# Cells of edges padded to 64 slots instead of 128, in a four-layer graph network kernel

**Profile.** One profiled execution on the slowest core, in us unless ns is written; L12 is line 12 of the kernel. 1 busy time (PEld: TensorE's weight loads), 2 busy tenths in 40 slices (PEclk: granted clock), 3 DMA queues, 4 the chain that ended last, 5 costly groups with the idle time before them and its releaser, 6 DMA issues. The chain is left out here.

```text
span 8304.2 us, 164353 instructions
## 1 busy us (share of the span) xinstructions
PE 6105.0 (74%) x41195; PEld 4171.2 (50%) x41196; DVE 4942.5 (60%) x13987; ACT 2654.1 (32%) x5743; POOL 1320.4 (16%) x1232
## 2 busy tenths in 40 slices
PE   1454554277767677666997799688888999899996
PEld 1333333144456454422775699466663333377775
DVE  6555555455542666676113344555558999877776
ACT  2100000144450566500774000366660000044443
POOL 0677777200000233300000000000000000000000
PEclk9999999855567899898998899677778999999998
DMA  1000000100020122100334200111110000022221
GB/s 70 2 3 3 3 3 3 40 3 3 3 96 2 52 72 73 61 6 20 94 94 104 45 2 2 58 56 57 57 57 5 2 2 2 14 56 55 55 55 34
DMA packets 258954, 295.47 MB, mean 36 GB/s; under 512 B 53888, under 2 KB 250872, under 8 KB 257073
## 3 DMA queue, kind: packets, MB, share of 16 engines
q1 hardware_dynamic: 231308, 285.63, 11.5%
q0 software_dynamic: 27520, 8.06, 1.5%
HBM read 159.65 MB, written 132.97 MB: 35 GB/s over the span
## 5 line engine op out<-in xcount | busy, mean ns | idle before, releaser
L1365 DVE TENSOR_REDUCE gat_max_group_top<-gat_max_ps_m 125x1 f32<-125x512 f32 x1880 | 1186.8, 803 | 122.5 <-PE gat_max_ps_m L1339 110.3
L501 POOL DMA_INDIRECT slots<-place_stage,place_stage_i x825 | 983.9, 1193 | 360.1 <-issue 357.5
L1337 PE MATMUL gat_max_ps_m<-gat_max_marks,g_axis 128*125 128x512 bf16 x1880 | 818.5, 435 | 126.8 <-DVE gat_max_group_top L1365 84.3
L1095 ACT ACTIVATE gat_score_hot<-gat_score_ps_apart 125x512 bf16<-125x512 f32 x1504 | 815.0, 598 | 275.6 <-PE gat_score_ps_apart L1088 275.4
L1804 PE MATMUL gat_sum_ps_y<-gat_sum_y,gat_sum_oh 128*125 128x260 f32 x3008 | 746.5, 391 | 56.5 <-issue 55.1
L1337 PEld LDWEIGHTS gat_max_ps_m<-gat_max_marks,g_axis 128*125 128x125 bf16 x1880 | 251.0, 133 | 926.3 <-DVE gat_max_group_top L1365 923.9
L1881 DVE TENSOR_TENSOR gat_sum_y<-gat_sum_z,gat_sum_y 128x256 f32<-128x256 f32 x1504 | 569.6, 420 | 230.4 <-ACT gat_sum_y L1847 230.4
L764 DVE TENSOR_TENSOR first_counts<-first_counts,build_blk 125x125 f32 x1504 | 430.8, 286 | 340.5 <-PE build_blk L732 136.7
L1088 PE MATMUL gat_score_ps_apart<-gat_score_marks,g_axis 128*125 128x512 bf16 x1504 | 582.6, 463 | 43.8 <-DMA gat_score_marks<-marks 38.3
L1804 PEld LDWEIGHTS gat_sum_ps_y<-gat_sum_y,gat_sum_oh 128*125 128x125 f32 x3008 | 535.2, 188 | 156.3 <-issue 83.1
L1023 PE MATMUL prop_acc<-prop_parts,second_counts 125*125 125x192 bf16 x6250 | 532.1, 249 | 87.8 <-DMA second_counts<-countsd 65.4
(11 more groups left out here) (400 smaller groups left out, 10709.6 us busy)
## 6 DMA issues: line engine op xcount, KB each, us to landing
stash_h<-gat_score_z SPq DMA_DIRECT2D x376, 136.0 KB, 1.7
gat_sum_z<-stash_h SPq DMA_DIRECT2D x376, 136.0 KB, 2.1
stash<-gat_score_z SPq DMA_DIRECT2D x376, 132.0 KB, 1.7
gat_sum_z<-stash SPq DMA_DIRECT2D x376, 132.0 KB, 2.1
countsd<-first_counts SPq DMA_DIRECT2D x1, 17089.8 KB
second_counts<-countsd SPq DMA_DIRECT2D x1, 17089.8 KB
slots<-place_stage,place_stage_i POOLq DMA_INDIRECT x825, 2.6
sort_attrs<-in_edge_attr_dram SPq DMA_DIRECT2D x1, 6445.3 KB
```

Of the source, the lines that this page charges most:

```text
L501: pool.indirect_dma_start(out=rows, out_offset=bass.IndirectOffsetOnAxis(stage_i[:, half, t:t + 1], 0), in_=stage[:, half, t, :], in_offse ...
L1095: act.activation(self.hot[s][k % HOT][:, :], self.ps[s][:, :], ACT.Relu).then_inc(self.ready, 1)
L1337: pe.matmul(bank[:, :], g.axis[:, 1, 1, :], marks.group(k // GH, k % GH), start=True, stop=False)
L1365: v.tensor_reduce(group_top[b][:, h:h + 1], ps_m[(k * H + h) % 8][:, :], AX_X, ALU.max).then_inc(reduced, 1)
```

**Starting point.**

- time, median of 3 runs: 8311.95 us (8302.35 to 8316.75)
- profiled execution: 8305.96 us, span 8304.2 us
- busy: TensorE 6105.0 us (74%), VectorE 4942.5 (60%), ScalarE 2654.1 (32%), GpSimd 1320.4 (16%)
- mean granted TensorE clock: 0.878 of full
- scatter, L501: 825 indirect DMAs, 983.9 us, and 357.5 us of issue between them, on GpSimd
- sort ahead of the scatter: 26 table loads in the counting 33.4 us, scans L296 44.7 us, base pass L314 21.8 us

**Reference program.**

```python
h = jnp.maximum(_layernorm(x, axis=-1), 0.0)
a_edge = jnp.einsum('ehc,hc->eh', ew, att_edge)
alpha = a_src_n[src2] + a_dst_n[dst2] + a_edge
alpha = jnp.where(alpha >= 0, alpha, 0.2 * alpha)
amax = jax.ops.segment_max(alpha, dst2, num_segments=n)
ae = jnp.exp(alpha - amax[dst2])
denom = jax.ops.segment_sum(ae, dst2, num_segments=n)
msg = xw[src2] * (ae / denom[dst2])[:, :, None]
agg = jax.ops.segment_sum(msg, dst2, num_segments=n)
```

**Change tried.** Cells are padded to units of 64 slots, two units to a tile, so 1,216 tiles and 304 groups hold all edges. A tile can now hold edges of two source chunks (of one destination chunk). In the score passes each tile gathers its source rows by two matmuls, one for each half, with one-hot rows that are zero in the other half; in the block counts each half of a tile gives its own product, added to its own cell, with two buffers of products instead of four. The chunk numbers are read for each group (8 units) instead of for each four groups. In the single-head score pass the distances have two buffers. Some matmuls take the new `axis_full`, in which the 120 rows that were zero hold +1 and -1 in equal number. In the sort, TensorE also totals each cell while counting, the scans start at the cell's base, a first activation stands ahead of the counting loop, and the map is made in three places between the placements.

```diff
-NI = 94
+NI = 76
+UNIT = P // 2
+UT = P // UNIT
+SPREAD = P + UNIT
...
 # sort, count
+                                pe.matmul(whole[:, :], oh_d[k][:, t, :], oh_s[k][:, t, :],
+                                          start=first and k == 0 and t == 0, stop=last and k == 1 and t == GT - 1)
                                 mm = pe.matmul(cnt[k][:, t * CH:(t + 1) * CH], oh_d[k][:, t, :], oh_s[k][:, t, :],
                                                start=True, stop=True)
...
+                    act.activation(spark[:, :], g.iota_part[:, :], ACT.Copy)
                     with act.Fori(0, n_iter) as i:
...
 # sort, prefix
+                    done(v.tensor_scalar(pre[:, :, 0], base[:, :], float(UNIT), None, ALU.mult))
                     for cs in range(CH):
                         last = v.tensor_tensor_scan(pre[:, cs, :], pre[:, cs, :], pre[:, cs, :], 0.0,
                                                     ALU.add, ALU.bypass)
...
-                    done(v.scalar_tensor_tensor(
-                        out=pre[:, :, :], in0=base[:, :].rearrange("p (c a) -> p c a", a=1)
-                        .to_broadcast([CH, CH, EPAD + 1]), scalar=float(P), in1=pre[:, :, :],
-                        op0=ALU.mult, op1=ALU.add))
...
 # sort, place
-                    with v.Fori(1, NB) as i:
+                    with v.Fori(1, NB // 4) as i:
                         step(i, False)
+                    count_ends(range(0, U * UT // 2))
+                    with v.Fori(NB // 4, NB // 2) as i:
+                        step(i, False)
+                    count_ends(range(U * UT // 2, U * UT))
+                    with v.Fori(NB // 2, 3 * NB // 4) as i:
+                        step(i, False)
+                    name_chunks()
+                    with v.Fori(3 * NB // 4, NB) as i:
+                        step(i, False)
...
 # build_counts
-                                       g.axis[:, 0, :, :].rearrange("k s l -> k (s l)"), start=True, stop=True)
+                                       g.axis_full[:, :, :].rearrange("k s l -> k (s l)"), start=True, stop=True)
...
-                        mm = pe.matmul(blk[k % 4][:, t * LO:(t + 1) * LO], oh[k % 4][:, t, 0:LO],
-                                       oh[k % 4][:, t, LO:2 * LO], start=True, stop=True)
+                        for u in range(UT):
+                            e = slice(u * UNIT, (u + 1) * UNIT)
+                            mm = pe.matmul(blk[k % 2][u][:, t * LO:(t + 1) * LO], oh[k % 4][e, t, 0:LO],
+                                           oh[k % 4][e, t, LO:2 * LO], start=True, stop=True)
...
-                        if k % GH == 0:
-                            cell = chunks_of(nc, v, where, i * 2 + k // GH, HALF, most=CH * CH - 1)
+                        cell = chunks_of(nc, v, where, n, GRP * UT, most=CH * CH - 1)
                         v.wait_ge(multiplied, n + 5)
-                        for t in range(GRP):
-                            cells = counts[:, bass.ds(cell[(k % GH) * GRP + t] * LO, LO)]
-                            v.wait_ge(added, (n + 4) * GRP + t)
-                            v.tensor_tensor(cells, cells, blk[k % 4][:, t * LO:(t + 1) * LO], ALU.add
+                        for t in range(GRP * UT):
+                            cells = counts[:, bass.ds(cell[t] * LO, LO)]
+                            v.wait_ge(added, (n + 2) * GRP * UT + t)
+                            v.tensor_tensor(cells, cells, blk[k % 2][t % UT][:, t // UT * LO:(t // UT + 1) * LO], ALU.add
                                             ).then_inc(added, 1)
...
 # gat2_score (gat_score: the same, with its columns() on axis_full)
-        hots = Hots(g, st, marks)
+        hots = Hots(g, st, marks, 2)
...
                         for t in range(GRP):
-                            pe.matmul(out, hots.hot[0][k % HOT][:, e],
-                                      l_parts[:, bass.ds(cs, 1), :].rearrange("p a f -> p (a f)"),
-                                      start=True, stop=False)
+                            for u in range(UT):
+                                pe.matmul(out, hots.unit(k, t, u),
+                                          l_parts[:, bass.ds(chunk[t * UT + u], 1), :].rearrange("p a f -> p (a f)"),
+                                          start=(u == 0), stop=False)
...
                         mm.then_inc(gathered, 1)
+                        if k + 1 < KT:
+                            chunk, to = chunks_of(nc, pe, where, n + 1, GRP * UT), chunks_of(nc, pe, dsts, n + 1, 1)
```

More of the change, by code:

```diff
@@ L49 @@
 DX = D + 2
-assert NT >= (EDGES + CH * CH * (P - 1)) // P + CH * (GRP - 1) and LO * CH == NODES and EP * ET == EDGES
+assert NT * UT >= (EDGES + CH * CH * (UNIT - 1)) // UNIT + CH * (GRP * UT - 1) and LO * CH == NODES and EP * ET == EDGES
 REC = 6
@@ L199, in sort_edges @@
         pre = st.sb("pre", [CH, CH, EPAD + 1], F32)
+        totals = st.sb("totals", [CH, CH], F32)
+        ends = st.sb("ends", [NI, CH * CH], F32)
+        unit_no = st.sb("unit_no", [NI, U * UT], F32)
         with Stage(nc, "count") as s2:
@@ L206, in sort_edges @@
             cnt = [s2.ps(f"cnt{k}", [CH, 512], F32) for k in range(2)]
+            whole = s2.ps("whole", [CH, CH], F32)
+            spark = s2.sb("spark", [P, 1], F32)
             hot = s2.sem("hot")
@@ L223, in _ @@
                                     .to_broadcast([EP, GT, CH]), ALU.is_equal).then_inc(hot, 1)
+                    v.wait_ge(counted, 2 * n_iter + 2)
+                    v.tensor_copy(totals[:, :], whole[:, :])
                 @block.tensor
@@ L227, in _, with step @@
                     pe.sem_inc(counted, 2)
-                    with pe.Fori(0, n_iter) as i:
+                    def step(i, first, last):
                         for k in range(2):
@@ L235, in _ @@
                             mm.then_inc(counted, 1)
+                    step(0, True, False)
+                    with pe.Fori(1, n_iter - 1) as i:
+                        step(i, False, False)
+                    step(n_iter - 1, False, True)
                 @block.scalar
@@ L248, in sort_edges @@
         with Stage(nc, "prefix") as s2:
-            tiles = s2.sb("tiles", [CH, CH], F32)
+            units = s2.sb("units", [CH, CH], F32)
             upto = s2.sb("upto", [CH, CH], F32)
@@ L269, in _ @@
                 def _(pool):
-                    pool.iota(tile_no[:, :], [[1, U]], base=0, channel_multiplier=U,
+                    pool.iota(unit_no[:, :], [[1, U * UT]], base=0, channel_multiplier=U * UT,
                               allow_small_or_imprecise_dtypes=True).then_inc(numbered, 1)
@@ L285, in _ @@
                                  .to_broadcast([NI, CH * CH])).then_inc(end_in, 16)
[L286 to L290, removed]
+                    sp.wait_ge(end_in, 32)
                 @block.vector
@@ L294, in _ @@
                     done = Chain(v, chain_sem)
+                    done(v.tensor_scalar(units[:, :], totals[:, :], UNIT / 2 - 0.5, 1.0 / UNIT, ALU.add, ALU.mult))
+                    done(v.tensor_scalar(units[:, :], units[:, :], MAGIC, MAGIC, ALU.add, ALU.subtract))
+                    done(v.tensor_tensor_scan(upto[:, :], units[:, :], units[:, :], 0.0, ALU.add, ALU.bypass))
+                    done(v.tensor_tensor(base[:, :], upto[:, :], units[:, :], ALU.subtract))
+                    row_end = upto[:, CH - 1:CH]
+                    done(v.tensor_scalar(row_end, row_end, 1.0 / (GRP * UT), (GRP * UT - 1) / (2.0 * GRP * UT),
+                                         ALU.mult, ALU.add))
+                    done(v.tensor_scalar(row_end, row_end, MAGIC, MAGIC, ALU.add, ALU.subtract))
+                    done(v.tensor_scalar(row_end, row_end, float(GRP * UT), None, ALU.mult))
+                    v.sem_inc(summed, 1)
+                    v.wait_ge(row_base, 1)
+                    done(v.tensor_scalar(end[:, :], upto[:, :], rows[:, 0:1], None, ALU.add))
+                    v.sem_inc(end_out, 1)
+                    done(v.tensor_scalar(base[:, :], base[:, :], rows[:, 0:1], None, ALU.add))
+                    done(v.tensor_scalar(pre[:, :, 0], base[:, :], float(UNIT), None, ALU.mult))
                     for cs in range(CH):
@@ L300, in _ @@
                     v.wait_ge(chain_sem, done.n)
[L301 to L312, removed]
@@ L324, in _ @@
[L324 to L334, removed]
+                    v.wait_ge(numbered, 1)
         KB, GT, SB = 16, 4, 8
@@ L377, in sort_edges @@
             looked, l_used = s2.sem("looked"), s2.sem("l_used")
+            hits = s2.sb("hits", [NI, CH * CH], F32)
+            tb = s2.sb("tb", [NI, U * UT], F32)
+            td = s2.sb("td", [NI, U * UT], F32)
+            ts = s2.sb("ts", [NI, U * UT], F32)
+            srcs = s2.sb("srcs", [NI, U * UT], I32)
+            dsts = s2.sb("dsts", [NI, KG], I32)
+            cells = s2.sb("cells", [NI, U * UT], I32)
             chain_sem, staged = s2.sem("chain"), s2.sem("staged")
```

(104 more changed lines are left out.)

35 lines of the change are left out of this document (8 added, 27 removed).

**Estimate beforehand.** Most passes were taken to pay a fixed rate per group, with VectorE's chained adds pacing the block counts. 515 - 545 - 60 - 65 = -155 us, shaded a little faster, gave 8,110 us, between 7,900 and 8,310.

**Outcome.** New time over old: 1.0097, so slower.

The kernel with units of 64 slots takes 8387.22 us (median of 4 runs, 8383.5 to 8398.55) against 8309.83 us before (4 runs): a ratio of 1.0097, 95% interval 1.0084 to 1.011. It is about 77 us slower, where 8,110 us was predicted. The profiled execution took 8390.48 us, its span is 8388.7 us, the mean granted clock 0.863.

A forecast was written before the change was run, and what follows sets the result against it.

The forecast's parts named there:

- Fewer groups in the maximum and sum passes: Single-head and four-head maximum and sum passes: 72 groups less at unchanged rates save 73, 108, 176 and 187 us, about 545 us.
- The block counts: VectorE sets the pace; eight adds and an own number read make 304 groups of 4.17 us, 515 us more.
- The sort and the map of marks: Work ahead of the placements loses 50 us, the smaller map of marks another 15; placements, paced by GpSimd, stay.
- The score passes: Both score passes: four more gather matmuls and more frequent number reads eat most of 322 us, leaving 60 us saved.
- The shading: The sum of -155 us was shaded a little towards faster, because splitting the reads may hide them.
- The way to a slower kernel that was named: Eight-number reads cost as much as sixteen: some 140 us in block counts, 150 us per score pass; near 8,550 us.
- The clock: Block counts: whatever clock TensorE gets there cannot mend the 515 us more, as VectorE sets the pace.

**Why the prediction was wrong.**

The forecast was 8,110 us, some 200 us faster; the kernel came out at 8387.22 us, 77 us slower. The forecast added up four terms: 515 us more in the block counts, 545 us less in the maximum and sum passes, 60 us less in the two score passes, 65 us less in the sort. Three of them held, and that of the score passes had the wrong sign.

The main cause of the slower result is work that goes by the unit and by the group and that one sequencer does in order: 480 us more in the block counts, which was foreseen, and 234 us more in the two score passes, which was not, against 544 us saved in the maximum and sum passes and 87 us in the sort.

**Fewer groups in the maximum and sum passes: held.** 545 us were to be saved by 72 groups less at unchanged rates; the four passes fell by 69.0, 108.7, 177.4 and 189.0 us, 544.1 us together.

**The block counts: held.** 515 us more were expected, because a group needs eight adds in a row instead of four; 480.4 us were measured, at 4.04 us a group inside a turn of the loop (4.11 on average) against 4.17 expected. With four adds and one product per tile the pass lost 524.5 us. It is the largest cost of the change.

**The sort and the map of marks: held, a little small.** 65 us were expected, 87.2 us measured, nearly all of it ahead of the first scatter, which starts at 179.0 us instead of 253.8. The scatters themselves stay paced by GpSimd: 1,235.9 us from first to last before, 1,238.6 after.

**The score passes: the step that failed.** The prediction said that four more gather matmuls and more frequent number reads "eat most of" the 322 us that 72 groups cost, and left 60 us saved. No term was worked out for either. They cost 234.3 us: 143.5 in the single-head pass and 90.8 in the four-head one. That is 294 us off, more than the whole miss of 277 us. The traces before and after show what was left out. In the single-head pass before, TensorE stood 2.11 and 2.59 us by turns in "issue" (idle time that no other engine ends) at each read, once in four groups: 0.59 us a group. With a read in every group it stands there 1.24 us in seven groups of eight and 1.80 us in the eighth: 1.31 us a group, 0.72 more, or 220 us a pass. When four matmuls a group were left out, the pass lost 132.4 us, 0.44 us a group. 304 x (0.72 + 0.44) - 72 x 1.94 = +213 us, where 143.5 us were measured. Some 47 us of the difference is a saving that the sum does not have: TensorE's waits for ScalarE ahead of its distance matmuls fell from 52.8 to 5.5 us over the pass, which goes with the two buffers that the change gives the distances there; they were not tried alone. The rest is open, and so is the split of the four-head pass, where the granted clock rose from 0.76 to 0.85 as well.

The reads are on the path because one sequencer takes TensorE's work in program order: a register load, an address, a matmul. In the 1.24 us without a matmul it runs two loads, 0.588 and 0.306 us, and register work around them. With the numbers read once ahead of the loops, all gathers still done, the two score passes fell by 431 and 465 us, and in the single-head one TensorE was busy without a gap. Those 896 us hold the addresses worked out from the numbers too. With the numbers read for two groups at once, the kernel took 8140.09 us, 0.9795 of before: the two passes gave back 231 us, enough to turn the sign of the result.

The Trainium skill's page "Perfetto Trace Analysis" (Sequencer Loop) says that a sequencer pushes engine instructions into a queue and starts executing control instructions in ucode. The trace fits it, with both loads on TensorE's sequencer inside the 1.24 us of "issue" ahead of a matmul.

**The shading.** The four terms gave -155 us, and the forecast went some 47 us lower, because splitting the reads might hide them. They were not hidden: they stood in "issue" in every group.

**The way to a slower kernel that was named** was that a read of eight numbers costs as much as one of sixteen. It does not: 0.59 against 1.10 us on VectorE, 0.59 against 1.29 on TensorE. What was overlooked is the second read, of one destination: 0.304 us, almost the 0.334 us of four, and the register work around each read.

**The clock.** The prediction said of the block counts that no clock of TensorE could mend them. The clock was 0.50 there before, after and in every run, so another one was never tried; at that same 0.50 the pass fell from 1249.5 to 824.0 us when its numbers were read once, so the clock was not what held it. Putting the rows of zeros back moved neither the clock nor the time.

Not tried: the counts with their reads alone taken away. The run with fixed numbers took the address work away as well, so how the 0.75 us between groups and the 0.427 us of an add divide into reading, address and waiting rests on the timeline.

**What to carry to other kernels.**

When work is cut into finer units, write a term for everything that goes by the unit, register reads and addresses too; they are in no busy share and show only as "issue" and on the sequencer's lines. A pass whose engines are all less busy than before, with "issue" in front of its matmuls, may be paced by a sequencer: look at what stands on the sequencer's lines there, and read more numbers at once and less often, which gave back 231 us here. An operation in a chain costs its period in the chain, address work included, and not its busy time: 0.427 us against 0.286 for the adds here, each of which waits for the one before.

**What was not expected of the hardware.**

A register load of one number costs almost as much as one of four: on TensorE's sequencer one number took 0.304 us, four 0.334, eight 0.592, sixteen 1.286 us. From eight to sixteen on VectorE it is 0.063 us a number. The Trainium skill's page "Runtime: NRT & Kernel Launch" (Instruction fetch mechanics) gives TENSOR_LOAD about 200 ns a register, even in bulk. Here sixteen numbers from on-chip memory took 1.10 us on VectorE, a third of that for each, so for these loads the measurement decides.

An add whose address is fixed for the loop repeats every 0.326 us, one with a freshly computed address every 0.427 us, each waiting for the one before.

In one stretch of 100 us each, the granted clock of the four-head score pass was 0.76 before the change (a mix of the two levels, 1.2 and 2.4 GHz, TensorE busy 82.61 us), 0.85 with it (busy 75.61 us), 1.00 with the reads gone (2.4 GHz, busy 96.59 us) and 0.52 with four gathers fewer a group and the reads kept (nearly all at 1.2 GHz, busy 84.07 us).
